# A row-score slot moved forward and sums moved back in an attention step

## The chip, the cores and the metric

The kernel runs on one core of one Trainium2 chip. The metric is the device time of one execution in microseconds (us). Engines are TensorE (PE; its weight loads are PEld), VectorE (DVE), ScalarE (ACT), GpSimd (POOL) and SyncE (SP), which here only issues DMAs.

## The reference, cut to what matters

Two layers over x of 16 batches x 100 rows x 256 channels. Each layer adds a gated cross attention to a context of 361 keys x 192 channels and then a gated feed-forward part: in layer 0 two of eight experts for each batch, in layer 1 a dense one with rounded numbers.

```python
q = (x @ Wq.T); k, v = kv[0], kv[1]                      # 16 heads of 16 channels
attn = einsum('bhnd,bhmd->bhnm', q * scale, k)           # 100 x 361 for each head
attn = where(pad_mask, attn, -1e9); attn = softmax(attn, -1)
out = einsum('bhnm,bhmd->bhnd', attn, v)                 # back to 100 x 256
x = x + tanh(g_xattn[0]) * out                           # layer 1 has biases and a product with w_o
```

## The kernel before, in words

Every engine has its own instruction list, written out by hand; semaphores are the only order between the lists, and no planner is at work. Attention runs as a pipeline over the batches. Step b does four things for four different batches: it projects q and k of batch b+2 (`project`, n), computes row scores and their maxima for batch b (`rows`), computes turned scores, exponentials and weighted sums for batch b-1 (`attend`, m), and normalises the sums of batch b-2 (`finish`, f). Layer 0 has steps -2 to 17, layer 1 steps 16 to 33, of which the first two projections are done earlier. All four things are done in 12 steps of each layer; two steps near each layer's end have no projection, and the step behind them has no row scores.

**Scores.** q and k are cut into three bfloat16 parts each, so that a product of six pairs of parts gives float32 accuracy. `parts` holds them for one batch (two buffers), and SP's `fill` (L362, eight DMAs) lays them out by head in `stack` (three buffers). `fill` waits for q's cuts, the repeats, ScalarE's `second_k` and GpSimd's subtraction (L481).

**Row scores.** A row pair (`row_scores(b, i)`, i from 0 to 7, L831) computes two heads' scores, 100 x 361 each, into the two banks of `rows_ps`. Pair i waits until VectorE has read pair i-1 with `row_max` (L1256). After pair 7 VectorE cuts the maxima into three parts (`cut_max`, L1263 to L1272); TensorE turns them (`turn_max`, L733), ScalarE copies them (L543) and sends them by DMA into `stack`, where the turned scores of that batch need them.

**Turned scores.** `scores_T(m, c)` (L848) computes keys x rows for chunk c of four heads, in three parts of keys, into the three banks of `st_ps`. Each part waits until the exponential of the same part of chunk c-1 has read its bank. `exponentials(m, c)` is on ScalarE (L556), three for each chunk. `weighted_sums(m, c)` (L865) multiplies them with v, into `o_ps`.

**Sums.** `read_sums` (ScalarE, L536) copies the sums, `turn_sums` (TensorE, L796) turns them into `a_ps`, which it may write only when VectorE has read k from there (`rest_of_k`, L1210). `normalise_sums` (VectorE, L1216 and L1220) divides by the denominators. In layer 0 `add_to_x` (L1240) adds the result to x and makes statistics; in layer 1 `turn_o` (L805), a copy on ScalarE (L561) and `project_out` (L814) come before that.

**Projections.** `project_v` (L724, L725), `turn_context`, `project_q` (L779), and `project_k` for two halves (L785, L787). VectorE reads q (`read_q`), cuts it (`cut_q`, four pieces, L1185 to L1193) and repeats parts of q and k (L1196 to L1203). ScalarE makes k's first part (`first_k`, L525) and, from what `rest_of_k` leaves, repeats of the second (`second_k`, L529). GpSimd subtracts for the third (L481). The first q cut and `first_k` wait until the fill of two steps ago has landed.

## Time and profile before

| | |
|---|---|
| median of 3 runs | 1014.87 us (1006.64 to 1020.17) |
| profiled execution | 1003.88 us; span 1002.1 us, mean granted TensorE clock 0.960 |
| TensorE busy | 922.2 us, 92% of the span |
| VectorE busy | 612.2 us, 61% |
| ScalarE busy | 460.6 us, 46% |
| GpSimd busy | 94.4 us, 9% |
| DMA | 105.98 MB, mean 106 GB/s |

Layer 0's attention steps lie from about 41 to 336 us, its experts up to 567, layer 1's steps up to about 875, the dense part behind that. A group of instructions that waits in its middle counts as busy through it. The number in square brackets at the end of a row of a timeline is the idle time ahead of the group and what ended it.

### The profile page before, as it was taken

How to read it: one execution, taken by the hardware profiler on the slowest of the kernel's cores; microseconds unless marked ns; L12 is line 12 of the kernel's file. 1: busy time of each engine (PE TensorE's matmuls, PEld its weight loads, DVE VectorE, ACT ScalarE, POOL GpSimd, SP SyncE). 2: the span in 40 equal slices, each digit the busy share in tenths (PEclk: the TensorE clock that was granted, in tenths of full speed). 3: DMA queues.
4: the chain of work that ended last, by engine and by line, in shares of the span. 5: the costliest groups of instructions: out<-in, count | busy, mean ns of one | idle time of the engine just before them, and what ended most of it. 6: DMA issues, size and time to landing. Idle time of an engine off the chain costs nothing.

```text
span 1002.1 us, 22181 instructions
## 1 busy us (share of the span) xinstructions
PE 922.2 (92%) x8619; PEld 678.4 (68%) x8619; DVE 612.2 (61%) x1359; ACT 460.6 (46%) x933; POOL 94.4 (9%) x73
## 2 busy tenths in 40 slices
PE   4589999899988999999999989999999998789996
PEld 3456666666656888989888756667566665556664
DVE  2667777768664433333333557777677776377886
ACT  2245655666554421111122336565655554467673
POOL 0101010101000000000000001001001010023442
PEclk9689999999988999999999979999999998989999
DMA  5475656565663625444442553554734533000001
GB/s 127 81 170 114 146 121 144 110 134 133 127 159 106 201 86 173 165 145 150 160 136 96 101 121 72 113 134 94 155 70 86 110 60 58 2 1 1 17 17 33
DMA packets 92671, 105.98 MB, mean 106 GB/s; under 512 B 8820, under 2 KB 84020, under 8 KB 92468
## 3 DMA queue, kind: packets, MB, share of 16 engines
q1 hardware_dynamic: 89251, 102.62, 42.7%
q10 hardware_dynamic: 3316, 1.95, 0.8%
q8 instruction: 70, 1.15, 0.5%
q14 instruction: 34, 0.27, 0.1%
HBM read 57.10 MB, written 1.64 MB: 59 GB/s over the span
## 4 chain that ended last, share of the span: by engine, by line
PE 76%; DVE 12%; ACT 4%; issue 4%; DMA 2%; POOL 0%; DVEq 0%; SPq 0%; ACTq 0%
PE st_ps L926 11%; PE rows_ps L831 7%; PE st_ps L848 7%; PE st_ps L911 6%; PE rows_ps L911 6%; DVE rowmax L1256 4%; PE a_ps L785 4%; PE st_ps L724 4%; PE a_ps L787 4%; PE st_ps L725 4%; PE rows_ps L956 4%; PE o_ps L865 4%; PE o_ps L779 3%; PE st_ps L974 3%; PE a_ps L974 2%
## 5 line engine op out<-in xcount | busy, mean ns | idle before, releaser
L1256 DVE TENSOR_REDUCE rowmax<-rows_ps 100x2 f32<-100x722 f32 x256 | 232.7, 909 | 135.3 <-PE rows_ps L831 134.1
L556 ACT ACTIVATE probs<-st_ps 128x400 f32<-128x400 f32 (+1 forms) x384 | 162.1, 508 | 128.2 <-PE st_ps L848 128.2
L831 PE MATMUL rows_ps<-stack 96*128 96x361 bf16 x512 | 126.0, 328 | 23.9 <-DVE rowmax L1256 23.3
L481 POOL TENSOR_TENSOR parts<-krest,parts 128x722 bf16<-128x722 f32 x32 | 47.7, 1490 | 776.6 <-ACT parts L529 776.6
L926 PE MATMUL st_ps<-expert_w,stack 128*100 x512 | 115.9, 379 | 0.0
L848 PE MATMUL st_ps<-stack 99*128 99x100 bf16 x1536 | 104.7, 214 | 10.0 <-ACT probs L556 4.1
L848 PEld LDWEIGHTS st_ps<-stack 99*128 99x128 bf16 x1536 | 79.0, 100 | 50.3 <-ACT probs L556 24.3
L926 PEld LDWEIGHTS st_ps<-expert_w,stack 128*100 128x100 f32 x512 | 83.1, 167 | 22.2
L865 PE MATMUL o_ps<-probs,v 128*32 128x100 f32 (+1 forms) x3072 | 94.5, 256 | 0.0
L623 ACT ACTIVATE stack<-stack 128x800 f32<-128x800 f32 x32 | 27.8, 870 | 144.4 <-DVE stack L1317 144.4
L865 PEld LDWEIGHTS o_ps<-probs,v 128*32 128x32 f32 (+1 forms) x3072 | 65.6, 111 | 35.3 <-issue 20.1
L831 PEld LDWEIGHTS rows_ps<-stack 96*128 96x128 bf16 x512 | 42.7, 102 | 57.1 <-DVE rowmax L1256 34.9
L724 PE MATMUL st_ps<-wv,ctxT 128*128 128x256 f32 (+1 forms) x192 | 62.6, 409 | 0.4 <-DVE x L1341 0.4
L500 ACT ACTIVATE v<-st_ps 128x256 f32<-128x256 f32 (+1 forms) x96 | 36.4, 383 | 55.9 <-PE st_ps L725 52.8
L725 PE MATMUL st_ps<-wv,ctxT 65*128 65x256 f32 (+1 forms) x192 | 60.6, 398 | 0.0
L486 POOL TENSOR_TENSOR expert_w<-expert_w 128x400 f32<-128x400 f32 x32 | 45.3, 1415 | 119.5 <-ACT expert_w L692 119.4
L785 PE MATMUL a_ps<-ctxT,wk 128*128 128x361 f32 x128 | 54.1, 505 | 0.0
L956 PE MATMUL rows_ps<-xnT_all,expert_w 128*128 128x400 f32 x128 | 50.8, 523 | 1.3 <-ACT expert_w L676 1.3
L787 PE MATMUL a_ps<-ctxT,wk 65*128 65x361 f32 x128 | 51.9, 487 | 0.0
L1341 DVE SCALAR_TENSOR_TENSOR x<-st_ps,weight_all,x 100x256 f32<-100x256 f32 x32 | 15.5, 484 | 56.3 <-PE st_ps L926 56.0
L529 ACT ACTIVATE parts<-krest 128x1444 bf16<-128x1444 f32 x32 | 45.5, 1421 | 6.6 <-DVE krest L1210 6.6
L779 PE MATMUL o_ps<-xnT,wq 128*128 128x100 f32 x256 | 36.8, 291 | 9.9 <-ACT xnT L506 9.8
(164 smaller groups left out, 1367.3 us busy)
## 6 DMA issues: line engine op xcount, KB each, us to landing
stack<-parts SPq DMA_DIRECT2D x256, 172.9 KB, 4.4
stack<-in_e_w SPq DMA_DIRECT2D x21, 1024.0 KB, 5.0
parts<-in_e_w SPq DMA_DIRECT2D x11, 1024.0 KB, 5.2
expert_w<-in_e_w SPq DMA_DIRECT2D x16, 512.0 KB, 4.5
context<-in_ctx SPq DMA_DIRECT2D x32, 192.0 KB, 3.6
context<-in_ctx SPq DMA_DIRECT2D x32, 78.8 KB, 3.6
expert_w<-in_f_w SPq DMA_DIRECT2D x2, 1024.0 KB
out_x<-x SPq DMA_DIRECT2D x16, 100.0 KB
```

The source lines that it names most:

```text
L556: act.activation(probs[c % P_BUFS][0:rows, kt, :], st_ps[0:rows, kt, 0:CHUNK * S], ACT.Exp, scale=SCALE).then_inc(exp_done, 1)
L724: pe.matmul(st_ps[0:rows, kt, 0:C], ctxT[n % 2][:, 0, keys], wv[:, 0, :], start=True, stop=False)
L725: pe.matmul(st_ps[0:rows, kt, 0:C], ctxT[n % 2][0:LO + 1, 1, keys], wv[0:LO + 1, 1, :], start=False, stop=True).then_inc(v_ps, 1)
L785: pe.matmul(a_ps[:, g, 0:SC], wk[:, 0, g * 128:(g + 1) * 128], ctxT[n % 2][:, 0, :], start=True, stop=False)
L787: pe.matmul(a_ps[:, g, 0:SC], wk[0:LO + 1, 1, g * 128:(g + 1) * 128], ctxT[n % 2][0:LO + 1, 1, :], start=False, stop=True).then_inc(k_ps, 1)
L831: last = pe.matmul(rows_ps[:, j, 0:SC], stack[r][0:SROWS, of_head(h, 0, 128)], stack[r][0:SROWS, of_head(h, S, SC)], start=True, stop=True)
L848: last = pe.matmul(st_ps[:, kt, j * S:(j + 1) * S], stack[r][:, of_head(h, S + kt * KSTEP, 128)], stack[r][:, of_head(h, 0, S)], start=Tru ...
L865: last = pe.matmul(o_ps[j * VW:(j + 1) * VW, c * S:(c + 1) * S], v[n % 2][0:rows, kt, at:at + VW], probs[c % P_BUFS][0:rows, kt, j * S:(j ...
L911: last = pe.matmul(h_ps[j][:, half, (f % 4) * S:(f % 4 + 1) * S], w1[r][:, g, f * 128:(f + 1) * 128], xnT_all[:, g, b, 0:S], start=(g == 0 ...
L926: last = pe.matmul(y_ps, act_hid[j][:, f, :], w2[:, f, e, :], start=(f == 0), stop=(f == FT - 1))
L956: last = pe.matmul(rows_ps[:, f % H_BANKS, 0:N], f_w1[:, g, f * 128:(f + 1) * 128], xnT_all[:, g, QUAD * q:QUAD * (q + 1), 0:S], start=(g ...
L1256: dve.tensor_reduce(rowmax[:, i:NH:HG], rows_ps[0:S, :, 0:SC], AX.X, ALU.max).then_inc(rows_read, 1)
```

## The change

The work is the same; three lists change their order. On TensorE row pair 3 comes ahead of the turned scores of chunk 0, k's second half and row pair 4 come between the scores of chunks 0 and 1, the weighted sums of a chunk follow the scores of the next chunk, row pair 6 comes ahead of the scores of chunk 3, and the turned sums come behind them. On ScalarE `first_k` comes ahead of the exponentials of chunk 1. On VectorE q's cuts and repeats come ahead of row maximum 4, the repeat of k ahead of row maximum 6, the normalised sums ahead of row maximum 7 and the sum into x behind it. `repeat_parts` becomes `repeat_q` and `repeat_k`.

```diff
--- before.py
+++ after.py
@@ -595,9 +595,10 @@
                         read_ctxT(n)
                     if attend:
                         exponentials(m, 0)
-                        exponentials(m, 1)
                     if project:
                         first_k(n)
+                    if attend:
+                        exponentials(m, 1)
                     if s == 13 and layer == 0:
                         exp_logits(0)
                     if attend:
@@ -1011,39 +1012,39 @@
                         row_scores(b, 2)
                     if project:
                         project_k(n, 0)
+                    if rows:
+                        row_scores(b, 3)
                     if attend:
                         scores_T(m, 0)
-                    if rows:
-                        row_scores(b, 3)
-                    if attend:
-                        scores_T(m, 1)
-                    if project:
-                        project_k(n, 1)
-                    if rows:
-                        row_scores(b, 4)
                     if s == B:
                         if layer == 0:
                             first_product(0, (1,))
                         else:
                             hidden_tile(1)
+                    if project:
+                        project_k(n, 1)
+                    if rows:
+                        row_scores(b, 4)
                     if attend:
+                        scores_T(m, 1)
                         weighted_sums(m, 0)
+                    if rows:
+                        row_scores(b, 5)
+                    if attend:
                         scores_T(m, 2)
-                    if rows:
-                        row_scores(b, 5)
+                        weighted_sums(m, 1)
+                    if rows:
+                        row_scores(b, 6)
+                    if attend:
+                        scores_T(m, 3)
                     if finish:
                         turn_sums(f)
-                    if attend:
-                        weighted_sums(m, 1)
-                        scores_T(m, 3)
-                    if rows:
-                        row_scores(b, 6)
+                    if rows:
+                        row_scores(b, 7)
                     if attend:
                         weighted_sums(m, 2)
                     if finish and layer == 1:
                         turn_o(f)
-                    if rows:
-                        row_scores(b, 7)
                     if attend:
                         weighted_sums(m, 3)
                     if finish and layer == 1:
@@ -1192,15 +1193,17 @@
                     else:
                         dve.tensor_tensor(q_slot(n, 2), qrest[:], q_slot(n, 1), ALU.subtract).then_inc(q_cut, 1)
 
-                def repeat_parts(n):
-                    dve.tensor_copy(parts[n % 2][:, 3:6:2, :, 0:S], q_slot(n, 0).unsqueeze(1).to_broadcast([128, 2, G, S]))\
-                        .then_inc(repeated, 1)
+                def repeat_q(n):
+                    dve.wait_ge(q_cut, 4 * n + 3)
+                    dve.tensor_copy(parts[n % 2][:, 3:6:2, :, 0:S],
+                                    q_slot(n, 0).unsqueeze(1).to_broadcast([128, 2, G, S])).then_inc(repeated, 1)
+                    dve.tensor_copy(q_slot(n, 4), q_slot(n, 1)).then_inc(repeated, 1)
+
+                def repeat_k(n):
                     dve.wait_ge(k1_made, n + 1)
                     dve.tensor_copy(parts[n % 2][:, 1:3, :, S:SW],
                                     parts[n % 2][:, 0, :, S:SW].unsqueeze(1).to_broadcast([128, 2, G, SC]))\
                         .then_inc(repeated, 1)
-                    dve.wait_ge(q_cut, 4 * n + 3)
-                    dve.tensor_copy(q_slot(n, 4), q_slot(n, 1)).then_inc(repeated, 1)
 
                 def rest_of_k(n):
                     dve.wait_ge(k1_made, n + 1)
@@ -1375,33 +1378,35 @@
                         read_q(n)
                     if rows:
                         row_max(b, 2)
+                    if project:
+                        cut_q(n, 0)
+                        cut_q(n, 1)
                     if project and n + 1 < limit_of(n):
                         normalise(n + 1)
+                    if rows:
+                        row_max(b, 3)
                     if 8 <= s < 8 + FIRST:
                         normalise_early(layer, s - 8)
-                    if rows:
-                        row_max(b, 3)
+                    if project:
+                        cut_q(n, 2)
+                        cut_q(n, 3)
+                        repeat_q(n)
+                    if rows:
                         row_max(b, 4)
                     if project:
                         rest_of_k(n)
-                        cut_q(n, 0)
                     if rows:
                         row_max(b, 5)
                     if project:
-                        cut_q(n, 1)
+                        repeat_k(n)
+                    if rows:
+                        row_max(b, 6)
                     if finish:
                         normalise_sums(f)
-                        if layer == 0:
-                            add_to_x(f, 1)
-                    if project:
-                        cut_q(n, 2)
-                    if rows:
-                        row_max(b, 6)
-                    if project:
-                        cut_q(n, 3)
-                        repeat_parts(n)
                     if rows:
                         row_max(b, 7)
+                    if finish and layer == 0:
+                        add_to_x(f, 1)
                     for piece in range(4):
                         if rows:
                             cut_max(b, piece)
@@ -1493,7 +1498,8 @@
                     rest_of_k(n)
                     for piece in range(4):
                         cut_q(n, piece)
-                    repeat_parts(n)
+                    repeat_q(n)
+                    repeat_k(n)
 
                 add_output(28)
                 normalise(B + 1)
```

## Rows read from the trace of the kernel before

**Rows 1.** By stretch: us, then busy us (instructions) of PE, PEld, DVE, ACT, POOL, clock, DMA, GB/s.

```profile
143.91:160.80 16.89, 16.07 (x205) 11.12 (x201) 12.63 (x29) 10.08 (x22) 1.46 (x2) 1.00 0.62 133
177.75:196.69 18.94, 16.32 (x205) 11.10 (x202) 13.12 (x32) 12.19 (x25) 1.46 (x2) 1.00 0.56 119
283.72:301.07 17.35, 14.85 (x181) 9.77 (x177) 11.36 (x28) 7.07 (x17) 1.35 (x1) 0.80 0.71 162
...
677.50:695.30 17.80, 17.28 (x208) 11.99 (x207) 13.49 (x30) 10.26 (x23) 1.46 (x2) 1.00 0.49 98
713.40:735.26 21.86, 20.33 (x208) 13.82 (x207) 14.05 (x33) 12.31 (x27) 1.47 (x2) 0.84 0.41 79
```

**Rows 2.** TensorE's timeline, plain layer-0 step: start, us, line, operation, out<-in, count, idle ahead.

```profile
149.56 0.77 PE L785 MATMUL a_ps<-ctxT,wk 128*128 128x361 f32 x2
...
150.78 0.70 PE L848 MATMUL st_ps<-stack 99*128 99x100 bf16 x12
...
151.78 1.14 PE L848 MATMUL st_ps<-stack 99*128 99x100 bf16 x12
...
155.64 0.47 PE L831 MATMUL rows_ps<-stack 96*128 96x361 bf16 x2
156.37 0.62 PE L796 MATMUL a_ps<-ident,oT 128*100 128x128 f32 x4 [0.26 <-issue]
156.92 0.72 PE L865 MATMUL o_ps<-probs,v 128*32 128x100 f32 x24
157.58 0.71 PE L848 MATMUL st_ps<-stack 99*128 99x100 bf16 x12
158.13 0.47 PE L831 MATMUL rows_ps<-stack 96*128 96x361 bf16 x2
158.53 0.73 PE L865 MATMUL o_ps<-probs,v 128*32 128x100 f32 x24
159.74 0.48 PE L831 MATMUL rows_ps<-stack 96*128 96x361 bf16 x2 [0.48 <-DVE rowmax L1256]
...
163.06 0.23 PE L733 MATMUL a_ps<-identb,mparts 100*48 100x100 bf16 x1
```

**Rows 3.** Timelines of ScalarE and GpSimd, the same step.

```profile
159.20 1.42 ACT L529 ACTIVATE parts<-krest 128x1444 bf16<-128x1444 f32 x1
...
160.69 1.46 POOL L481 TENSOR_TENSOR parts<-krest,parts 128x722 bf16<-128x722 f32 x1 [15.44 <-ACT parts L529]
```

**Rows 4.** VectorE's timeline, the same step.

```profile
149.76 0.91 DVE L1256 TENSOR_REDUCE rowmax<-rows_ps 100x2 f32<-100x722 f32 x1
...
155.37 0.90 DVE L1210 TENSOR_TENSOR krest<-a_ps,parts 128x722 f32<-128x722 f32 x1
...
158.20 0.48 DVE L1240 SCALAR_TENSOR_TENSOR x<-o,tg,x 100x256 f32<-100x256 f32 x1
...
161.55 0.64 DVE L1263 TENSOR_SCALAR mparts<-rowmax 100x16 bf16<-100x16 f32 x1
```

**Rows 5.** VectorE's writes to parts, by line, whole run: duration ns min/median/max, first and last start.

```profile
L1185 DVE CAST parts<-qf x32: 257/260/263, 23.3 to 820.5; 128x200 bf16<-128x200 f32 x32
...
L1193 DVE TENSOR_TENSOR parts<-qrest,parts x32: 357/360/812, 24.3 to 823.8; 128x200 bf16<-128x200 f32 x32
...
L1203 DVE COPY parts<-parts x32: 204/210/1480, 25.2 to 824.7; 128x200 bf16<-128x200 bf16 x32
```

**Rows 6.** TensorE's timeline, plain layer-1 step.

```profile
691.04 0.71 PE L848 MATMUL st_ps<-stack 99*128 99x100 bf16 x12
...
694.36 1.11 PE L814 MATMUL a_ps<-expert_w 128*100 128x256 f32 x4 [0.15 <-ACT expert_w L561]
```

**Rows 7.** TensorE's timeline, layer 1's eighth step.

```profile
722.42 1.14 PE L848 MATMUL st_ps<-stack 99*128 99x100 bf16 x12 [1.27 <-ACT probs L556]
```

**Rows 8.** Timeline of SP's DMA issues, the next step.

```profile
162.30 8.62 SPq L362 DMA_DIRECT2D stack<-parts  x8
```

**Rows 9.** The page's DMA issues: count, KB each, median us to landing.

```profile
stack<-parts SPq DMA_DIRECT2D x256, 172.9 KB, 4.4
```

More of the change, by code:

```diff
@@ L1013, in step @@
                         project_k(n, 0)
-                    if attend:
-                        scores_T(m, 0)
                     if rows:
@@ L1018, in step @@
                     if attend:
-                        scores_T(m, 1)
-                    if project:
-                        project_k(n, 1)
-                    if rows:
-                        row_scores(b, 4)
+                        scores_T(m, 0)
                     if s == B:
@@ L1028, in step @@
                             hidden_tile(1)
+                    if project:
+                        project_k(n, 1)
+                    if rows:
+                        row_scores(b, 4)
                     if attend:
+                        scores_T(m, 1)
                         weighted_sums(m, 0)
-                        scores_T(m, 2)
                     if rows:
                         row_scores(b, 5)
+                    if attend:
+                        scores_T(m, 2)
+                        weighted_sums(m, 1)
[3 more added lines that the diff above has]
+                        scores_T(m, 3)
                     if finish:
                         turn_sums(f)
-                    if attend:
-                        weighted_sums(m, 1)
-                        scores_T(m, 3)
                     if rows:
-                        row_scores(b, 6)
+                        row_scores(b, 7)
                     if attend:
```

## The prediction

> **What bounds the kernel now.** I read the busy times by stretch first [rows 1]. TensorE is busy for 16.07 of the 16.89 us of a plain layer-0 step and for 17.28 of the 17.80 us of a plain layer-1 step; VectorE stays at 12.6 to 13.5 us and ScalarE at 10.3 or less. The reader is to see an engine that is nearly always busy, but partly because it waits inside groups: a group paced by its waits counts as busy. The time of a step therefore has to come from the starts of TensorE's groups [rows 2]. In them the scores of chunk 1 take 1.14 us where those of chunk 0 take 0.70: each of their three parts waits for an exponential. The turned sums come 0.73 us behind row pair 5, where the next group comes 0.40 us behind row pair 6, so they lose 0.33. Row pair 7 loses 0.48 to the maxima.
>
> The stretch from the scores of chunk 3 (157.58) to the next step's turned maxima (163.06) is 5.48 us, and here TensorE does not set the pace. Behind the exponentials of chunk 3 come ScalarE's second repeat of k (159.20) and GpSimd's third part of k (160.69, 1.46 us) [rows 3]. VectorE's first cut of the maxima, 0.64 us long, begins at 161.55 and ends at 162.19, right behind GpSimd's 162.15 [rows 4]. The turned maxima are waiting for the cuts behind it. So a step is two pieces in series: turned maxima to scores of chunk 3, set by TensorE with its waits, and from there to the next turned maxima, set by this chain.
>
> **The change part by part, for a plain layer-0 step** (call 157.58 the mark).
> - Projection of k's second half and row pair 4 now lie between the scores of chunks 0 and 1. The wait for the exponentials goes: 1.14 - 0.70 = 0.44.
> - The turned sums go behind the scores of chunk 3: 0.33 of waiting and 156.92 - 156.37 = 0.55 of work leave the piece ahead of the mark.
> - Row pair 6 comes ahead of the mark: 158.53 - 158.13 = 0.40 is added.
> - Sum ahead of the mark: 0.44 + 0.33 + 0.55 - 0.40 = 0.92 less.
> - Behind the mark TensorE has scores 0.55, turned sums 0.55, row pair 7 0.40, two groups of sums, then the same 2.26 from the new step's start (160.80, rows 1) to 163.06. With 0.66 for a group of sums that is 5.08, and the chain still gives 5.48. Row pair 7's wait of 0.48 disappears into the chain, so it brings nothing: what is late next is the turned maxima, by about 0.4.
> - Row pair 3 moves ahead of the scores of chunk 0 and costs its issue in another place, nothing in sum. It needs row maximum 2, which ends at 149.76 + 0.91 = 150.67 [rows 4]; TensorE gets there at 150.78. That is cover by about 0.1, and if it goes TensorE waits by as much.
> - q's parts move ahead: two cuts stand ahead of row maximum 3, two cuts and two copies ahead of row maximum 4. By their medians they are 0.26 + 0.36 and 0.26 + 0.36 + 0.26 + 0.21 = 1.09, the first copy set at the cut's 0.26 [rows 5]. Between pairs 3 and 4 TensorE now has 0.40 + 0.55 and a k projection of 150.78 - 149.56 = 1.22, together 2.2 us, and a row maximum takes 0.91, so they fit. The rest of k (0.90) then stands between maxima 4 and 5 [rows 4]: 0.91 + 0.90 is 1.8, less some overlap, against 0.40 + 0.55 + 0.66 = 1.6 from one pair to the next, with some slack from the stretch before. This is the thinnest place: I take nothing for it, and 0.3 a step as the other end.
> - The first k part on ScalarE stands between exponentials 0 and 1. It starts when k is there and ends before the scores of chunk 2 ask; nothing.
> - The normalised sums come ahead of row maximum 7 and the sum into x behind it. The first cut of the maxima waits for GpSimd anyway, which covers them.
> - The moves release the same DMAs as before. SP's fill waits for GpSimd's part, which stays at 3.11 behind the mark, so the queue sees the same distances in a shorter step: 8.62 us of issues [rows 8] and a landing of 4.4 [rows 9] fit into 16.
>
> In a plain layer-1 step the piece ahead of the mark loses the same 0.92. Behind it the output projection starts 694.36 - 691.04 = 3.32 us after the scores of chunk 3 and waits for ScalarE's copy behind the same second repeat [rows 6]; the turned sums, pair 7, o and three groups need about 3.1, so this chain stays, too.
>
> Some VectorE operations on SBUF are held in this trace: q's last subtraction, 0.36 by its median, has a longest of 0.81, and the last copy, 0.21, one of 1.48 [rows 5], and the first cut ends with GpSimd [rows 3, 4]. The sum into x now stands close to GpSimd's start; if it is held, the sum for the change falls from 27 to 21 (rival 2). The Trainium skill ("SBUF — State Buffer", section "Who interferes with whom") states a rule that would do it: a VectorE instruction with two inputs in SBUF and a GpSimd one that reads SBUF exclude each other, and whichever starts first keeps the port. The rows agree with it as far as they go; for this sum no row shows it.
>
> There are 12 full steps in each layer: 24 x 0.92 = 22. **Special steps:** each layer's eighth step has a table load ahead of its exponentials. It takes 18.94 - 16.89 = 2.05 more than a plain one in layer 0 and 21.86 - 17.80 = 4.06 in layer 1 [rows 1]; in the second the scores of chunk 1 wait for 1.27 [rows 7] and the granted clock is 0.84 over the step. A k projection and a row pair, 1.6 us, now cover the gap, but ScalarE stays as late, and its first k part stands between the late exponentials 0 and 1, so the scores of chunks 1 and 2 still wait. Between nothing and 1.6 I take 0.9 of waiting that is left: 1.1 and 3.2 are gained beyond a plain step's 0.92. Layer 0's step kept a clock of 1.00 through the same kind of wait, so the fall is no certain part of it. (The Trainium skill, "TensorE: Matmul & The Clock Gate", Part 1, lets the clock follow how busy the engine has recently been; by it the 2 us that layer 1's step loses beyond layer 0's would go with the wait.) The first attending step and the step behind the last row scores of each layer I put at 1 together, as they have only part of the groups. The steps without a projection (two in each layer) have rows back to back, with or without scores between them; I take zero. The one from 283.72 already fell to a clock of 0.80 [rows 1], and row pair 3 no longer has scores ahead of it to fill its wait: bounds +1 and -5 over four steps.
>
> Sum: 22 + 1.1 + 3.2 + 1 = 27 us. The profiled execution took 1003.88 us (span 1002.1), so 977. The median of the runs shown, 1014.87, lies 1.1% above it; I take the same 27 off it: **988 us**. Bounds: if all row margins fail by 0.3 in each step, -7; if the step with the lowered clock keeps it, -2; the four steps without projection, -5; if the cuts of the maxima slip in ahead of GpSimd and layer 0's chain of 5.48 falls to TensorE's 5.08, +5. That is gains of 13 to 33, 982 to 1002.
>
> **The rivals.**
> 1. *VectorE sets the pace.* Row pair, maximum, next row pair is a loop of 0.47 + 0.91 and two releases, about 1.5 us, and with the rest of k or its repeat in it 1.7. TensorE offers 0.40 + 0.55 + 0.66 = 1.6 from pair 5 to 6 and 0.40 + 0.55 + 0.55 = 1.5 from 6 to 7. If every step loses 0.5 there, 24 x 0.5 = 12 of the 27 go: gain 15, 1000 us. For it: all margins are near 0.1. Against it: VectorE has only 12.6 us of work in a step of 16.
> 2. *The sum into x is held.* If GpSimd starts ahead of it, the sum of 0.48 us [rows 4] waits for GpSimd's end and the cuts stand behind it: 0.5 in each of 12 layer-0 steps, 6 us, gain 21, 994 us. It decides if the sum begins later than 3.11 behind the mark; behind row pair 7 (0.55 + 0.55 + 0.47) and its maximum, which the normalised sums delay by 0.2 or so, I make it 2.7. (This is what the Trainium skill's rule on "SBUF — State Buffer" would do.)
> 3. *Slower: VectorE waits for the fill.* The first q cut must not overwrite the parts until the fill of two steps ago has landed, and it now stands ahead of row maximum 3 instead of behind the rest of k (155.37), some 5 us earlier. A late landing would stop all maxima. In the trace the fill is issued by 162.30 + 8.62 = 170.9 and lands 4.4 later, at 175.3 [rows 8, 9]; two steps on, the cut would come at 177.75 + 150.67 - 143.91 = 184.5. It decides once a landing takes 13 us. At 15, 2 us in each of 24 steps come back, 48 against 27: 1036 us.
> 4. *Nothing moves,* because the waits reappear at the turned maxima in full: 1010 to 1015. It needs the chain behind the mark to grow by the 0.92, and none of its parts is edited.
>
> **How the numbers follow.** Forecast 0.56 (982 to 994), rival 1 0.24, rival 2 0.08, rival 3 0.05, rival 4 0.07. A measurement of this kernel tells 2%, or 20 us, from no change; the runs of before spread by 1.3%. Faster by over 2%: the forecast and most of rival 2, 0.62. Within: rivals 1 and 4 and the rest, 0.31. Slower: rival 3 and a part of 4, 0.07. The range that leaves out 2 in 10 is 977 to 1005; the low end is the gain of 33 and the spread of the median.
>
> **What would show it.** Right: scores of chunk 1 at 0.7 us; no wait ahead of the turned sums; a new wait of about 0.4 ahead of the turned maxima in layer 0, none in layer 1; plain steps of 16.0 and 16.9; the eighth step of layer 1 at a clock near 1.00. Wrong: row pairs 5, 6 or 7 waiting for the maxima in each step (rival 1); a sum into x of more than 0.48 (rival 2); a first q cut preceded by idle time that a DMA ends (rival 3).

## The result and the profile after

The changed kernel took 965.17 us by the median of 5 runs (963.12 to 966.85), the kernel before 1015.56 (5 runs, 1006.64 to 1020.17): a ratio of 0.955, interval 0.951 to 0.959. Measured again beside later experiments it took 964.99 (6 runs), ratio 0.954 (0.950 to 0.959). The forecast was 988 with a range of 977 to 1005; the gain came out at 50 us where 27 were forecast. The profiled execution took 964.23 us (span 962.4, granted clock 0.961), that of before 1003.88 (span 1002.1, 0.960): between these two the gain is 40. The other 10 lie in the executions of the kernel before, which differ by their granted clock; the last experiments come to that.

By stretch, the same five steps as in [rows 1] (us, then busy us of each engine, clock, DMA share, GB/s):

```profile
130.36:145.69 15.33, 15.29 (x205) 11.39 (x201) 13.27 (x29) 9.96 (x23) 1.46 (x1) 1.00 0.65 137
161.02:177.75 16.73, 16.05 (x206) 11.40 (x202) 13.77 (x32) 12.11 (x26) 1.46 (x1) 1.00 0.67 149
257.12:274.60 17.48, 14.29 (x182) 9.64 (x178) 11.38 (x28) 7.23 (x18) 1.46 (x1) 0.80 0.73 168
645.55:662.21 16.66, 16.61 (x209) 12.25 (x208) 14.34 (x30) 10.30 (x23) 1.47 (x2) 1.00 0.55 106
678.85:696.32 17.47, 17.30 (x209) 12.26 (x208) 14.90 (x33) 12.18 (x27) 1.47 (x2) 1.00 0.51 100
```

A plain layer-0 step is 15.33 instead of 16.89 and TensorE is busy for all but 0.04 of it; a plain layer-1 step 16.66 instead of 17.80. The eighth steps win 2.21 and 4.39, and the second is now at a clock of 1.00, where it was at 0.84. The step without projection takes 17.48 instead of 17.35 and stays at 0.80.

Timelines of TensorE, VectorE and GpSimd in the plain layer-0 step, which answer to [rows 2 to 4]; the mark, as in the prediction, is the start of the scores of chunk 3, here 142.93:

```profile
132.67 0.23 PE L734 MATMUL a_ps<-identb,mparts 100*48 100x100 bf16 x1
...
137.28 0.47 PE L832 MATMUL rows_ps<-stack 96*128 96x361 bf16 x2
137.59 0.70 PE L849 MATMUL st_ps<-stack 99*128 99x100 bf16 x12
...
139.72 0.70 PE L849 MATMUL st_ps<-stack 99*128 99x100 bf16 x12
...
142.93 0.70 PE L849 MATMUL st_ps<-stack 99*128 99x100 bf16 x12
...
144.10 0.48 PE L832 MATMUL rows_ps<-stack 96*128 96x361 bf16 x2
...
147.53 0.47 PE L832 MATMUL rows_ps<-stack 96*128 96x361 bf16 x2
148.01 0.23 PE L734 MATMUL a_ps<-identb,mparts 100*48 100x100 bf16 x1
```

```profile
145.57 0.47 DVE L1243 SCALAR_TENSOR_TENSOR x<-o,tg,x 100x256 f32<-100x256 f32 x1
145.96 0.17 DVE L1266 TENSOR_SCALAR mparts<-rowmax 100x16 bf16<-100x16 f32 x1
146.08 0.43 DVE L1249 BATCH_NORM_STATS2 stats<-x 100x6 f32<-100x256 f32 x1
146.42 1.11 DVE L1270 SCALAR_TENSOR_TENSOR mrest<-rowmax,mparts 100x16 f32<-100x16 f32 x1
...
147.78 0.17 DVE L1275 TENSOR_TENSOR mparts<-mrest,mparts 100x16 bf16<-100x16 f32 x1
```

```profile
146.04 1.46 POOL L481 TENSOR_TENSOR parts<-krest,parts 128x722 bf16<-128x722 f32 x1 [13.87 <-ACT parts L529]
```

The reader is to see four things. The scores of chunk 1 take 0.70, and no group shows a wait. From the mark to the turned maxima it is 148.01 - 142.93 = 5.08, where it was 5.48. GpSimd still starts 146.04 - 142.93 = 3.11 behind the mark, but the first cut of the maxima now begins at 3.03, just ahead of it, and takes 0.17 instead of 0.64. What GpSimd holds now is the second cut, `mrest`: it lasts 1.11, up to GpSimd's end.

In layer 1 the output projection starts 661.26 - 657.95 = 3.31 behind the mark, as before (3.32, [rows 6]):

```profile
657.95 0.70 PE L849 MATMUL st_ps<-stack 99*128 99x100 bf16 x12
...
661.26 1.11 PE L815 MATMUL a_ps<-expert_w 128*100 128x256 f32 x4
```

q's last subtraction and last copy, whose longest were 0.81 and 1.48 [rows 5], are no longer held anywhere (by line: minimum, median and maximum in ns):

```profile
L1194 DVE TENSOR_TENSOR parts<-qrest,parts x32: 369/370/371, 19.4 to 773.1; 128x200 bf16<-128x200 f32 x32
...
L1200 DVE COPY parts<-parts x32: 211/213/217, 19.8 to 773.6; 128x200 bf16<-128x200 bf16 x32
```

**The start-up**, for which the forecast had no term but 0.5 for the first attending step. Before, q's parts stood behind the rest of k, and the last copy met GpSimd in both projection steps ahead of the first rows (VectorE, GpSimd, TensorE of the kernel before):

```profile
25.20 1.48 DVE L1203 COPY parts<-parts 128x200 bf16<-128x200 bf16 x1
26.60 4.66 DVE L1428 BATCH_NORM_STATS2 expert_w<-x 100x6 f32<-100x256 f32 x14
...
44.90 1.48 DVE L1203 COPY parts<-parts 128x200 bf16<-128x200 bf16 x1
46.30 0.90 DVE L1256 TENSOR_REDUCE rowmax<-rows_ps 100x2 f32<-100x722 f32 x1
```

```profile
24.91 1.70 POOL L481 TENSOR_TENSOR parts<-krest,parts 128x722 bf16<-128x722 f32 x1 [22.71 <-ACT parts L529]
44.61 1.69 POOL L481 TENSOR_TENSOR parts<-krest,parts 128x722 bf16<-128x722 f32 x1 [18.00 <-ACT parts L529]
```

```profile
34.44 2.03 PE L779 MATMUL o_ps<-xnT,wq 128*128 128x100 f32 x8 [9.79 <-ACT xnT L506]
...
47.25 0.48 PE L831 MATMUL rows_ps<-stack 96*128 96x361 bf16 x2 [1.36 <-DVE rowmax L1256]
```

After it, q's parts are cut while TensorE projects k:

```profile
19.82 0.21 DVE L1200 COPY parts<-parts 128x200 bf16<-128x200 bf16 x1
...
22.36 4.67 DVE L1433 BATCH_NORM_STATS2 expert_w<-x 100x6 f32<-100x256 f32 x14
```

```profile
30.22 2.03 PE L780 MATMUL o_ps<-xnT,wq 128*128 128x100 f32 x8 [7.33 <-ACT xnT L506]
...
39.11 0.48 PE L832 MATMUL rows_ps<-stack 96*128 96x361 bf16 x2
```

The statistics of x start 26.60 - 22.36 = 4.24 earlier and TensorE's next projection of q 4.22 earlier; the first row maximum no longer stands behind a held copy, so row pair 1 does not wait 1.36. By the start of step b2 it is 76.29 - 69.10 = 7.2 us.

Not all of this is the order's. The first rest of k already starts at 21.09 after, where it started at 22.47 before and at 21.30 to 22.36 in four more profiles of the kernel before. From there to TensorE's next projection of q it is 34.44 - 22.47 = 11.97 before and 30.22 - 21.09 = 9.13 after, the same within 0.02 in every profile of the old or the new order of the start-up: 2.84 come from the order. From that projection to row pair 1 it is 12.81 before and 8.89 after; other profiles have 12.0 to 12.8 and 8.9 to 9.6. Here the granted clock has a part: up to row pair 0 it was 0.51 in the profile of before and 0.69 in that of after.

The whole, from the starts of the steps (bN is batch step N, 0 to 31; "2nd" is a second execution of each kernel, spans 1012.4 and 962.6, nearer to the medians):

| stretch | before | after | gain | forecast | before, 2nd | after, 2nd | gain, 2nd |
|---|---|---|---|---|---|---|---|
| start to b2 | 76.29 | 69.10 | 7.2 | 0.5 | 78.20 | 69.57 | 8.6 |
| b2 to b7 (6 plain) | 101.46 | 91.92 | 9.5 | 5.5 | 101.65 | 91.93 | 9.7 |
| b8, table load | 18.94 | 16.73 | 2.2 | 2.0 | 21.63 | 16.72 | 4.9 |
| b9 to b13 | 87.03 | 79.37 | 7.7 | 4.6 | 87.01 | 79.36 | 7.7 |
| b14 to b17, experts | 322.35 | 321.68 | 0.7 | 0 | 323.66 | 321.82 | 1.8 |
| b18 to b23 (6 plain) | 107.33 | 100.05 | 7.3 | 5.5 | 107.08 | 100.06 | 7.0 |
| b24, table load | 21.86 | 17.47 | 4.4 | 4.1 | 21.86 | 17.46 | 4.4 |
| b25 to b30 | 109.25 | 102.06 | 7.2 | 4.6 | 108.90 | 103.42 | 5.5 |
| from b31 on | 157.59 | 164.02 | -6.4 | 0.5 | 162.41 | 162.26 | 0.2 |
| sum | 1002.1 | 962.4 | 39.7 | 27 | 1012.4 | 962.6 | 49.8 |

### The profile page after: what moved, and what is told of

It is laid out like the page before. It is cut to its first block, busy times and chain, and to the rows that moved or that the text cites. A ratio compares the mean times of both kernels' runs of the same rounds, so it can differ in the third digit from the quotient of the medians.

```text
span 962.4 us, 22181 instructions
## 1 busy us (share of the span) xinstructions
PE 901.0 (94%) x8619; PEld 683.6 (71%) x8619; DVE 626.5 (65%) x1359; ACT 458.8 (48%) x933; POOL 94.2 (10%) x73
## 3 DMA queue, kind: packets, MB, share of 16 engines
q8 instruction: 70, 1.15, 0.5%
## 4 chain that ended last, share of the span: by engine, by line
PE 89%; DVE 6%; issue 2%; DMA 2%; ACT 1%; POOL 0%; SPq 0%; DVEq 0%; ACTq 0%
PE st_ps L927 11%; PE rows_ps L832 10%; PE o_ps L866 8%; PE st_ps L849 8%; PE st_ps L912 6%; PE rows_ps L912 6%; PE st_ps L725 5%; PE st_ps L726 4%; PE rows_ps L957 4%; PE a_ps L786 4%; PE a_ps L788 4%; PE o_ps L780 3%; PE st_ps L975 3%; PE a_ps L975 2%; DVE rowmax L1259 2%; PE a_ps L815 2%
## 5 line engine op out<-in xcount | busy, mean ns | idle before, releaser
L556 ACT ACTIVATE probs<-st_ps 128x400 f32<-128x400 f32 (+1 forms) x384 | 164.8, 505 | 104.1 <-PE st_ps L849 103.6
L832 PE MATMUL rows_ps<-stack 96*128 96x361 bf16 x512 | 127.1, 331 | 20.0 <-DVE rowmax L1259 18.9
L849 PEld LDWEIGHTS st_ps<-stack 99*128 99x128 bf16 x1536 | 85.7, 100 | 23.6 <-DMA stack<-mT 4.7
L849 PE MATMUL st_ps<-stack 99*128 99x100 bf16 x1536 | 95.5, 212 | 3.8 <-DMA stack<-mT 3.5
L866 PE MATMUL o_ps<-probs,v 128*32 128x100 f32 (+1 forms) x3072 | 91.3, 256 | 0.0
L786 PE MATMUL a_ps<-ctxT,wk 128*128 128x361 f32 x128 | 52.0, 488 | 0.0
```

What stands on the lines that cost most here:

```text
L556: act.activation(probs[c % P_BUFS][0:rows, kt, :], st_ps[0:rows, kt, 0:CHUNK * S], ACT.Exp, scale=SCALE).then_inc(exp_done, 1)
L786: pe.matmul(a_ps[:, g, 0:SC], wk[:, 0, g * 128:(g + 1) * 128], ctxT[n % 2][:, 0, :], start=True, stop=False)
L832: last = pe.matmul(rows_ps[:, j, 0:SC], stack[r][0:SROWS, of_head(h, 0, 128)], stack[r][0:SROWS, of_head(h, S, SC)], start=True, stop=True)
L849: last = pe.matmul(st_ps[:, kt, j * S:(j + 1) * S], stack[r][:, of_head(h, S + kt * KSTEP, 128)], stack[r][:, of_head(h, 0, S)], start=Tru ...
L866: last = pe.matmul(o_ps[j * VW:(j + 1) * VW, c * S:(c + 1) * S], v[n % 2][0:rows, kt, at:at + VW], probs[c % P_BUFS][0:rows, kt, j * S:(j ...
```

## The experiments

The theory made after the result had three terms that add up: the piece ahead of the mark (TensorE's order), the piece behind it (the cuts of the maxima against GpSimd), and the start-up (q's parts). Its rivals gave all to one engine's order, or to the execution. Ratios are to the runs of the kernel before on the same chip (median 1010 to 1013).

**VectorE's order alone** (the kernel before with the diff's part for VectorE):

> The kernel before with VectorE's new order alone (q's parts first, sum into x behind row maximum 7); TensorE and ScalarE as before. Theory: the gain has three sources that add up: the start-up (about 7 us, from q's parts being cut during the projections of k), the piece ahead of the scores of chunk 3 (TensorE's order), the piece behind it (needs both). So here only the start-up's 5 to 8 us come, step b1 starts at 49.6 to 51 instead of 57.27, and a plain step stays within 0.2 of 16.89 and 17.80: span 994 to 998. Rival 'VectorE's order does it': plain steps fall by 0.8 or more, span below 980.

1020.41 us, ratio 1.010 (1.003 to 1.016): 1% longer, less than the 2% that count as slower here, and both sides missed. The start-up came (b2 starts at 69.41), but a plain layer-0 step took 17.28 and a layer-1 step 18.42 to 18.52. VectorE, GpSimd and TensorE in a layer-0 step, then TensorE in a layer-1 step:

```profile
103.75 1.49 DVE L1242 SCALAR_TENSOR_TENSOR x<-o,tg,x 100x256 f32<-100x256 f32 x1
```

```profile
103.50 1.47 POOL L481 TENSOR_TENSOR parts<-krest,parts 128x722 bf16<-128x722 f32 x1 [15.81 <-ACT parts L529]
```

```profile
106.26 0.22 PE L733 MATMUL a_ps<-identb,mparts 100*48 100x100 bf16 x1 [0.47 <-DVE mparts L1274]
...
698.41 0.39 PE L805 MATMUL a_ps<-ident,o 100*128 100x100 f32 x2 [0.97 <-DVE o L1222]
```

This is rival 2 of the prediction in another kernel: with TensorE's old order the sum into x begins 0.25 behind GpSimd's start and takes 1.49 instead of 0.48. In the changed kernel it begins 2.64 behind the mark, 0.47 ahead of GpSimd. In layer 1 the normalised sums, now behind row maximum 6, come too late for the turning of o in its old place.

**TensorE's and ScalarE's orders alone:**

> The kernel before with the new orders of TensorE and ScalarE and VectorE's old one. Theory: the piece ahead of the scores of chunk 3 falls by the 1.15 us it fell by in the changed kernel, but VectorE's old order has the normalised sums and the sum into x ahead of row maximum 6, so row pair 7 waits for the turned sums, which are now late: the piece behind it grows from 5.48 to about 7.3 in layer 0 and by some 1.5 in layer 1. A plain step gets 0.3 to 0.7 longer, the steps with a table load win about 4 in all, the start-up nothing: span 1000 to 1018, no gain. Rival 'TensorE's order does it': 24 steps win 1.2 each, span 970 to 978.

1087.93 us, ratio 1.068 (1.057 to 1.080). The mechanism is the expected one, the size is not: row pair 7 waits for 1.80 in each layer-1 step, and in layer 0 the granted clock falls to 0.71, so that a step takes 23.87 (TensorE, then one step by windows):

```profile
727.36 0.48 PE L832 MATMUL rows_ps<-stack 96*128 96x361 bf16 x2 [1.80 <-DVE rowmax L1257]
```

```profile
138.21:162.08 23.87, 21.53 (x205) 15.54 (x202) 12.65 (x29) 10.30 (x22) 2.64 (x1) 0.71 0.45 95
```

So neither VectorE's order nor that of TensorE and ScalarE gains in plain steps by itself; each needs the other.

**The start-up alone**, from both sides. The kernel before with the new order in the two steps ahead of the first rows, and the changed kernel with the old order there:

```
if project and s < 0: cut_q 0, 1 ahead of normalise; cut_q 2, 3, repeat_q, rest_of_k, repeat_k behind it
```

> The kernel before, with q's parts cut and repeated ahead of the rest of k in the two projection steps ahead of the first rows alone. Theory (the start-up is a term of its own of about 7 us): step b0 starts near 36, b1 near 50 instead of 57.27, the rest of the run is shifted, span 994 to 997. Rival (what is won at the start is given back at a later wait, as the cumulative gain moves anyway): span 1001 to 1003.

> The changed kernel with VectorE's old order in the two projection steps ahead of the first rows alone (q's parts cut and repeated behind the rest of k). Theory (the start-up is a term of its own that adds to the others): step b2 starts 6 to 8 us later than in the changed kernel, near 76 to 78, and nothing else moves: 970 to 974 us. Rival (the start's gain is given back later): 964 to 967.

The first: b2 starts at 68.76 instead of 76.29; 1001.79 us against 1013.31, ratio 0.992 (0.985 to 0.999). The second: b2 starts at 75.02 instead of 69.57, and the kernel takes 973.55, 8.6 more than the changed kernel beside it. The first median is the rival's figure, but the rival counted from the first profile's span of 1002.1; against the runs beside it the kernel gains 11.5 us by the medians. The term is there and adds to the others. By the starts of b2 it is worth 5 to 8 us, by the medians 9 to 12; the granted clock has a part in either.

**The cuts of the maxima behind GpSimd's start:**

```
 add_to_x(f, 1)
+add_to_x(f, 2)      # first statistic of x ahead of cut_max 0
```

> The changed kernel with the first statistic of x moved ahead of the first cut of the maxima in layer 0, so that the cuts begin some 0.4 us later, behind the start of GpSimd's third part of k. Theory: the piece behind the scores of chunk 3 fell from 5.48 to 5.08 because the first cut now gets in ahead of GpSimd; here it is held again, all later cuts stand behind GpSimd's end, and the piece returns to 5.4 to 5.5. Plain layer-0 step 15.65 to 15.75 instead of 15.33, layer 1 untouched at 16.65: 12 x 0.35 = 4, span 966 to 967. Rival (TensorE's own work sets the step whatever the cuts do): 15.33, span 962 to 963.

966.59 us; plain layer-0 step 15.54, layer 1 16.65. VectorE, GpSimd and TensorE:

```profile
146.56 1.11 DVE L1266 TENSOR_SCALAR mparts<-rowmax 100x16 bf16<-100x16 f32 x1
```

```profile
146.19 1.46 POOL L481 TENSOR_TENSOR parts<-krest,parts 128x722 bf16<-128x722 f32 x1 [14.08 <-ACT parts L529]
```

```profile
143.07 0.70 PE L849 MATMUL st_ps<-stack 99*128 99x100 bf16 x12
...
148.36 0.22 PE L734 MATMUL a_ps<-identb,mparts 100*48 100x100 bf16 x1 [0.22 <-DVE mparts L1275]
```

The first cut is held again and the turned maxima wait for 0.22; the piece behind the mark is 148.36 - 143.07 = 5.29. A chain behind GpSimd exists, as the forecast had it. Putting the cut behind GpSimd's start costs 0.21 a step, less than the 0.32 to 0.42 expected: the turned maxima come 0.71 behind GpSimd's end (146.19 + 1.46 = 147.65), where before they came 0.91 behind it (163.06 - 162.15), because the statistic, which then stood between the first cut and the second, is now ahead of both and is not held.

**ScalarE's order undone, and the scores of chunk 1 put back:**

```
 exponentials(m, 0)
+exponentials(m, 1)  # both kernels: ahead of first_k again
 first_k(n)
 scores_T(m, 0)
+scores_T(m, 1)      # second kernel alone: ahead of project_k(n, 1) and row_scores(b, 4)
```

> The changed kernel with ScalarE's old order (exponentials of chunk 1 ahead of the first k part). Theory: TensorE now gives the scores of chunk 1 behind the second k projection, so the first k part ends some 1.4 us later, the rest of k stands between row maxima 4 and 5, and row pair 6 waits for maximum 5 by 1.2 to 1.5. Plain steps 16.6 and 17.9 instead of 15.33 and 16.65: span 985 to 1000, more if the granted clock falls behind these waits. Rival (ScalarE has slack, its order costs nothing): span 962 to 965.

> The changed kernel with the scores of chunk 1 back right behind those of chunk 0, ahead of the second k projection, and ScalarE's old order, which belongs to it. Theory: their three parts wait for the exponentials again, 1.14 us instead of 0.70, and since TensorE sets the plain step of layer 0 now, each step gets 0.4 to 0.55 longer: 15.75 to 15.9 and 17.05 to 17.2, span 972 to 976. Rival (the wait only moves: what TensorE loses here, it no longer waits later): plain steps as in the changed kernel, span 962 to 965.

The first: 1002.30 us, ratio 0.992 (0.988 to 0.996), plain steps 16.65 and 17.97, +1.32 each, as expected (TensorE, VectorE):

```profile
136.74 0.48 PE L831 MATMUL rows_ps<-stack 96*128 96x361 bf16 x2 [1.25 <-DVE rowmax L1258]
```

```profile
134.95 0.91 DVE L1212 TENSOR_TENSOR krest<-a_ps,parts 128x722 f32<-128x722 f32 x1 [1.32 <-ACT parts L525]
```

The exponentials of one chunk ahead of the first k part eat nearly the whole gain of the plain steps. The second: 1011.03, ratio 1.001 (0.997 to 1.004), plain steps 16.68 and 17.99, +1.35 where 0.4 to 0.55 were expected:

```profile
126.56 0.70 PE L848 MATMUL st_ps<-stack 99*128 99x100 bf16 x12
127.56 1.14 PE L848 MATMUL st_ps<-stack 99*128 99x100 bf16 x12 [0.30 <-ACT probs L556]
...
131.30 0.48 PE L831 MATMUL rows_ps<-stack 96*128 96x361 bf16 x2 [0.35 <-DVE rowmax L1258]
```

The scores begin 1.00 behind those of chunk 0 instead of 0.54, take 1.14, and row pair 5 waits for 0.35: 0.46 + 0.44 + 0.35 = 1.25 of the 1.35. In the kernel before, row pair 3 stood in that gap.

The pair of kernels also tells of the clock in the eighth steps. In the second the scores of chunk 1 wait there for 1.58, and both steps are at 0.84 (21.24 and 21.93); in the first they do not wait, and both are at 1.00 (17.62 and 18.29). By windows, layer 0's eighth step of the second:

```profile
169.38:190.62 21.24, 19.01 (x205) 13.12 (x202) 13.85 (x32) 12.30 (x26) 1.46 (x1) 0.84 0.49 106
```

**The turned sums put back ahead of the sums of chunk 1:**

```
 scores_T(m, 2)
+turn_sums(f)        # and not behind scores_T(m, 3)
 weighted_sums(m, 1)
```

> The changed kernel with the turned sums back ahead of the weighted sums of chunk 1. Theory (TensorE's own work sets the plain step of layer 0; in layer 1 the chain from the scores of chunk 3 to the output projection does): 0.55 of work moves from behind the scores of chunk 3 to ahead of them. In layer 0 the cuts of the maxima then get in ahead of GpSimd and the step stays at 15.3 to 15.4; in layer 1 the output projection still starts 3.3 behind the scores, so the step grows by 0.4 to 0.55 to 17.05 to 17.2. Span 967 to 970. Rival (the chain of the third k part sets layer 0's step, too): 15.8 there as well, span 974 to 977.

979.73 us, ratio 0.971 (0.965 to 0.978), plain steps 15.78 and 17.08. Layer 1 came out as expected, with the output projection again 3.31 behind the scores of chunk 3, and layer 0 as the rival had it:

```profile
131.22 0.70 PE L849 MATMUL st_ps<-stack 99*128 99x100 bf16 x12
...
132.39 0.48 PE L832 MATMUL rows_ps<-stack 96*128 96x361 bf16 x2 [0.47 <-DVE rowmax L1260]
...
136.30 0.23 PE L734 MATMUL a_ps<-identb,mparts 100*48 100x100 bf16 x1
```

The piece behind the mark stays at 136.30 - 131.22 = 5.08, although the turned sums have left it, and the 0.45 of the step is lost ahead of the mark. Row pair 7 now waits for 0.47, as only the scores of chunk 3 stand between it and pair 6. The wait does not set the step: GpSimd starts at 134.33, 3.11 behind the mark, and the turned maxima come 0.51 behind its end, as in the changed kernel. The chain leaves room behind the mark, and the last place of the turned sums uses it.

**Steps without projection:**

```
 project_v(b, 0); row_scores(b, 0); project_v(b, 1); turn_max(m); row_scores(b, 1); project_v(b, 2)   # there only
```

> The changed kernel; in the four steps that attend without projecting (b14, b15, b30, b31) the projections of v are spread between row pairs 0, 1 and 2, which otherwise stand back to back. Theory (there the loop row pair, maximum, row pair of 1.49 us sets the pace, the waits of 1.0 ahead of pairs 2 and 3 pull the granted clock down, and the tail's 6 us were lost that way): each of the four steps wins 0.8 to 1.8, and b31 keeps a clock near 1.00: span 954 to 959. Rival (the transfer of the turned maxima into the stack is what the scores of chunk 0 wait for there): the waits move to the scores, under 0.5 per step, span 960 to 964.

> The changed kernel with the projections of v spread between row pairs in the four steps without projection, once more, with more rounds: 960 to 963 us if the 3 us by which it lay below the changed kernel are its own, 964 to 966 if they were the execution's.

> The changed kernel with the projections of v spread between row pairs in the four steps without projection, as in the run before, and in the two steps without attention (b0, b16) each row pair from the second on moved one place forward, so that two pairs fewer stand back to back at their end. Theory (the waits of 1.0 between row pairs back to back cost themselves and pull the granted clock down behind them): b0 and b16 win about 1 each, b1 and b17 up to 4 each if their half-clock starts go: 953 to 960 us. Rival (the clock falls there whatever the order): 960 to 964, as with the four steps alone.

> The changed kernel unedited, beside the next two on the same chip, and a second profile of it. Expected: 963 to 967 us, plain steps of 15.33 and 16.65 to the hundredth; if its stretches with a low granted clock lie elsewhere than in the first profile, they hang on the execution and not on the order of the work.

962.02 and 963.54 us for the first kernel (spread, run twice), 965.99 for the second, 964.99 (962.73 to 967.40) for the unedited one. The theory's 954 to 959 is refuted: b14 stays at 17.48, because row pair 1 waits 2.09 there for a maximum that VectorE gives late. The second run of spread (961.33 to 964.17) is 1.5 below the changed kernel, with overlapping ranges; no version is shown to be faster than it. Moving the pairs of b0 and b16 forward gains nothing (13.75 became 15.93 in b0). The unedited kernel's plain steps are the same to the hundredth in both profiles; its b30 took 18.30 in the second and 16.96 in the first.

**The kernel before, profiled again:**

> The kernel before unedited, for a second profile. Theory: its runs differ by how many stretches have a low granted clock; a run at a mean clock of 0.952 to 0.956 shows plain steps of the same 16.89 and 17.80, and 5 to 12 us more in steps at half clock than the first profile, which was at 0.960. Rival: its plain steps themselves get longer.

> The kernel before unedited, third profile. Theory: its plain steps are 16.89 and 17.80 in every execution; what differs is the steps with waits of over 1 us ahead of TensorE's groups (b0, b1, the table loads b8, b17, b24, and the stretch behind b31), which are at half clock in some executions: b8 at 18.9 or at 21.6, the stretch behind b31 at 157.6 or 162. Rival (the first profile's short stretch behind b31 is the rule): 157 to 158 here.

> The same, fourth profile: b8 at 18.9 or 21.6, the stretch behind b31 157.6 or 162 (theory: 162 is the usual one), plain steps of 16.89 and 17.80.

> The same, fifth profile: b8 at 18.9 or 21.6, the stretch behind b31 157.6 or 162 (theory: 162 is the usual one), plain steps of 16.89 and 17.80.

They took 1014.22, 1018.33, 1021.46 and 1002.11 us (spans 1012.4, 1016.5, 1019.7, 1000.3) at mean clocks of 0.953, 0.948, 0.945 and 0.963. Plain steps are 16.9 and 17.8 in all, within 0.3. By windows, b8 and the stretch from b31 on in the second execution, b8 in the fifth, and that stretch in the first and in the changed kernel's second:

```profile
179.85:201.48 21.63, 19.06 (x205) 12.87 (x201) 13.20 (x32) 12.12 (x25) 1.69 (x2) 0.84 0.49 105
849.99:1012.40 162.41, 143.72 (x797) 91.86 (x795) 108.63 (x230) 91.51 (x171) 45.53 (x32) 0.96 0.04 11
```

```profile
179.14:198.06 18.92, 16.29 (x205) 11.04 (x201) 13.11 (x32) 12.12 (x25) 1.45 (x2) 1.00 0.54 119
```

```profile
844.51:1002.10 157.59, 140.56 (x797) 90.58 (x795) 109.48 (x230) 91.64 (x171) 45.28 (x32) 0.97 0.04 11
```

```profile
800.34:962.60 162.26, 144.41 (x797) 93.57 (x795) 107.70 (x228) 91.54 (x171) 45.99 (x32) 0.94 0.04 11
```

In three of five executions b8 is at 0.84 and takes 21.5 to 21.6, and the last stretch takes 162 to 167; in two (the forecast's among them) b8 is at 1.00 and the last stretch takes 157.6. Layer 1's eighth step, b24, differs too: 0.84 (21.86) in the first and second execution, 1.00 (19.08) in the third, 0.92 (20.4 to 20.5) in the last two. The changed kernel's b8 took 16.72 to 16.73 at 1.00 in both its profiles, its b24 17.47. So the first profile of before was one of the short executions. Against it the change seems to lose 6 us at the end; against the others it loses nothing there, and it removes what b8 mostly cost. The medians, 50 us apart, compare with the usual execution.

## Why the prediction was wrong

The direction and the main mechanism were right, rivals 1 to 4 did not happen, and the forecast gain was too small by 23. Three steps failed: the chain behind the mark was held at a fixed length, the start-up was left out, and the gain of one profile was taken off the median; the piece ahead of the mark was mis-sized. No single one carries the miss, as the range's low end of 977 already had the chain's 5 us in it. In the columns of the second executions the gain exceeds the forecast by 9.7 in the four rows of plain steps, 8.1 in the start-up, 2.9 in b8 and 1.8 around the experts. By the prediction's steps:

- **Ahead of the mark.** The exponentials' wait and the turned sums' wait went as forecast. The piece fell by 1.15, from 16.89 - 5.48 = 11.41 to 142.93 - 132.67 = 10.26, and not by 0.92. Row pair 6 was taken at 0.40, from the place where weighted sums follow it [rows 2], and pairs 3 to 5 at what they took before. With scores behind it the next group starts 0.31 later (137.28 to 137.59): over the four pairs this is 0.41 less than forecast. The scores of chunks 1 and 2, with sums behind them now, take 0.63 to the next group's start and not 0.54: 0.18 more. The difference is 0.23 in each of 24 steps, 5.5 us.
- **Behind the mark: the step that failed.** The prediction says: "the chain still gives 5.48. Row pair 7's wait of 0.48 disappears into the chain, so it brings nothing". That the chain sets this piece was right; that its length is fixed was not. It hangs on whether the first cut gets in ahead of GpSimd, and that on when row maximum 7 is done, which the edit moved. Row pair 7 starts 144.10 - 142.93 = 1.17 behind the mark and not 159.74 - 157.58 = 2.16; 0.48 of this is its wait, the rest pair 6 and the sums of chunk 2, which no longer stand in front of it. So the first cut gets in, by 0.08, although the sum into x now stands ahead of it, and the statistic behind the cut is not held either. In the kernel before, the last cut ended at 162.84 + 0.17 = 163.01, and the turned maxima (163.06) came 0.91 behind GpSimd's end (162.15). Now the last cut ends at 147.78 + 0.17 = 147.95, and the turned maxima (148.01) come 0.51 behind GpSimd's end (147.50). GpSimd's start of 3.11 and its 1.46 are the same, so the piece is 0.40 shorter. I had this as a bound of +5; it came in full, 12 x 0.40 = 4.8. That the forecast's TensorE time for this piece was also 5.08 is luck: from row pair 0 to the turned maxima it is still 0.48, and 0.40 in layer 1 (647.29 to 647.69), where the cuts end earlier, so TensorE alone would need about 5.00 (an estimate from these two). The expected wait of 0.4 ahead of the turned maxima came as about 0.08. The last cut in the kernel before:

```profile
162.84 0.17 DVE L1272 TENSOR_TENSOR mparts<-mrest,mparts 100x16 bf16<-100x16 f32 x1
```

- **The start-up** had no term. The copy held for 1.48 stood in [rows 5] with its maximum only; nobody asked in which step it occurred. Two of its four times are in the steps where nothing covers it, and taking q's parts out of GpSimd's way there was worth 2.84 ahead of TensorE's next projection of q and the wait of 1.36 behind it. With the granted clock and the execution it came to 7.2 us.
- **The reference.** "I take the same 27 off" the median assumes that the granted clock of the special steps is the same in each execution. It is not: before's b8 and last stretch are at a low clock in three of five, and the change removed the first. That is some 10 us.
- **Right:** the eighth steps (2.2 and 4.4 against 2.0 and 4.1), though only against the first profile, so that the close match is partly luck: in the five executions before's b8 took 18.9 to 21.6 and its b24 19.1 to 21.9; layer 1's chain (3.31 against 3.32); zero for b14 at its clock of 0.80; the landing of the fill (4.5, and no DMA holds a q cut). The sum into x was put at 2.7 behind the mark, came at 2.64 and was not held; with VectorE's order alone it was held, on the condition that rival 2 named.
- **The row maxima** (rival 1) kept up in every plain step. With the turned sums elsewhere row pair 7 waits for 0.47, but behind the mark, where the chain covers it.

On the port, the rows shown agree with the rule that the Trainium skill states ("SBUF — State Buffer", section "Who interferes with whom"): beside GpSimd's subtraction, which reads SBUF, `mrest` with its two inputs in SBUF was held for 1.11 and the sum into x for 1.49, while the statistic with one input, begun at 146.08 while GpSimd ran, took its usual 0.43. The same section of the Trainium skill also lets copies, casts and tensor_scalar operations be held; the first cut's 1.11 in one run and the copy's 1.48 bear that out.

On the clock, the profiles settle more than the forecast dared to. In eight profiles, of the kernel before and of three kernels that also have the scores of chunk 1 ahead of k's second half, these scores wait for 1.26 to 1.58 in both eighth steps; 11 of the 16 steps were at a granted clock of 0.84 to 0.92 and five at 1.00. In nine profiles of kernels that have them behind it, and VectorE's new order in these steps, this wait is gone and all 18 were at 1.00. So the wait makes the fall possible, and not certain; what decides it in an execution was not tried. The Trainium skill ("TensorE: Matmul & The Clock Gate", Part 1) sets the clock by how busy the engine has recently been, and these steps agree with it.

## What to carry to other kernels

Where two limits end close together, work out both without the wait that is removed, and ask of each whether the edit moves what its length hangs on: here an operation of 0.17 us that had to start before another engine's. A maximum far above the median in a table by line deserves a look at where it occurs; it may stand where nothing hides it. And before a gain is taken off a median, look at more than one execution: a step with a wait of 1.3 us ahead of TensorE was at 0.84 in one execution and at 1.00 in the next.

## What was not expected of the hardware

- VectorE's order, and that of TensorE with ScalarE, lose alone (ratios 1.010 and 1.068) and win together (0.955).
- A wait of 1.25 ahead of one row pair in each step left the granted clock at 1.00 in plain steps of 16.65, while the new orders of TensorE and ScalarE alone, with a wait of 2.33 in each layer-0 step, took 23.3 to 23.9 us for five steps in a row (0.71 in the one shown) and then 18 to 20 us for the same work.
- GpSimd's subtraction takes 1.46 to 1.47 in the steps shown, and 1.69 to 1.70 in the start-up of before, where it began while VectorE's copy of k's parts (24.76 to 25.29) still ran: there the copy was first and GpSimd the one that took longer.
